# DLRM tower on one core: tables loaded as seven consecutive rows per partition, and the split's raw operand read from PSUM

### Which function is being tuned?

```python
e = jnp.stack([tbl_0[ids[:, 0]], tbl_1[ids[:, 1]], ..., tbl_25[ids[:, 25]]], axis=1)   # (2048, 26, 128)
T = jnp.concatenate([r_dense[:, None, :], e], axis=1)                                   # (2048, 27, 128)
Z = jnp.einsum('bnd,bmd->bnm', T, T)
iu0, iu1 = jnp.triu_indices(27, k=1)
h = jnp.concatenate([Z[:, iu0, iu1], r_dense], axis=1)                                  # 351 + 128 = 479
h = jnp.maximum(h @ W_top1 + b_top1, 0.0)                                               # 512
h = jnp.maximum(h @ W_top2 + b_top2, 0.0)                                               # 256
y = h @ W_top3                                                                          # 1
```

### What does the change do?

A table's rows 0 to 895 are now loaded with rows 7p to 7p+6 on partition p (one run of 3584 bytes), where before partition p had rows p, 128+p, ... (runs of 512 bytes); the last 104 rows lie as before, and the row numbers that VectorE compares with are made to match. ScalarE, after the rounded part of a piece, copies the piece in two halves into the two PSUM buffers `zps`, and VectorE subtracts from those in two instructions. A half is copied when the same half of the piece before has been subtracted. A stage buffer is free for the next load when it has been copied to PSUM. The products of the first pass wait until the last piece is split; the zeroing of `zps` at the start is gone. In the order of the loads, ids of the second and third table and tile 1's ids and dense rows now come between the first tables; VectorE makes three comparisons and three splits in another order at the start.

```diff
--- before.py
+++ after.py
@@ -75,6 +75,8 @@
     GT = P // GROUP
     TC = STAGE // P
     ROWS = [tables[f].shape[0] for f in TABLED]
+    FULL = min(ROWS) // P
+    assert FULL == max(ROWS) // P == TC - 1
     SLOTS = NT // 2
 
     ids_t = ids.rearrange("(t p) f -> t p f", p=P)
...
@@ -257,12 +260,17 @@
 
         @block.sync
         def _(sp):
+            def load_idx(i, k):
+                sp.dma_start(idx[:, k, :], ids_t[bass.ds(TILES * i + k, 1), :, :].rearrange("a p f -> p (a f)")
+                             ).then_inc(idx_ready[k], 16)
+
+            def load_dense(i, k):
+                sp.dma_start(emb[:, k, 0, :], dense_t[bass.ds(TILES * i + k, 1), :, :].rearrange("a p d -> p (a d)")
+                             ).then_inc(dense_ready[k], 16)
+
             def load_tile(i, k):
-                t = TILES * i + k
-                sp.dma_start(idx[:, k, :], ids_t[bass.ds(t, 1), :, :].rearrange("a p f -> p (a f)")
-                             ).then_inc(idx_ready[k], 16)
-                sp.dma_start(emb[:, k, 0, :], dense_t[bass.ds(t, 1), :, :].rearrange("a p d -> p (a d)")
-                             ).then_inc(dense_ready[k], 16)
+                load_idx(i, k)
+                load_dense(i, k)
 
             def load_ids_wide(i, t):
 
@@ -274,24 +282,19 @@
                              ids_rows[t:t + 1, bass.ds(i * NS, NS)].to_broadcast([P, NS])
                              ).then_inc(ids_wide_loaded[t % SLOTS], 16)
 
-            load_tile(0, 0)
-            for t in range(BUFS):
-                load_ids_wide(0, t)
-            load_tile(0, 1)
-            for t in range(BUFS, SLOTS):
-                load_ids_wide(0, t)
+            load_idx(0, 0)
+            load_ids_wide(0, 0)
             sp.wait_ge(stage_zero, len(stage))
             for n, (kind, x) in enumerate(PIECES):
                 if piece_before(n) is not None:
-                    sp.wait_ge(piece_lo, piece_before(n) + 1)
+                    sp.wait_ge(piece_raw, 2 * piece_before(n) + 2)
                 loaded, to = stage_loaded[STAGE_OF[n]], stage[STAGE_OF[n]]
                 if kind == "table":
-                    full, rows = ROWS[x] // P, tables[TABLED[x]]
-                    view = to.rearrange("p (c d) -> p c d", d=P)
-                    sp.dma_start(view[:, 0:full, :], rows[0:full * P, :].rearrange("(c p) d -> p c d", p=P)
+                    rows = tables[TABLED[x]]
+                    sp.dma_start(to[:, 0:FULL * P], rows[0:FULL * P, :].rearrange("(p c) d -> p (c d)", c=FULL)
                                  ).then_inc(loaded, 16)
-                    if ROWS[x] > full * P:
-                        sp.dma_start(view[0:ROWS[x] - full * P, full, :], rows[full * P:ROWS[x], :]
+                    if ROWS[x] > FULL * P:
+                        sp.dma_start(to[0:ROWS[x] - FULL * P, FULL * P:], rows[FULL * P:ROWS[x], :]
                                      ).then_inc(loaded, 16)
                 elif kind == "w2":
                     sp.dma_start(to.rearrange("p (c o) -> p c o", o=H2), w2.rearrange("(c p) o -> p c o", p=P)
@@ -299,7 +302,16 @@
                 else:
                     sp.dma_start(to.rearrange("p (c o) -> p c o", o=H1), w1[:, x:x + WPC, :]
                                  ).then_inc(loaded, 16)
-                if len(stage) <= n < len(stage) + NT - SLOTS:
+                if n == 0:
+                    for t in range(1, BUFS):
+                        load_ids_wide(0, t)
+                elif n == 1:
+                    load_dense(0, 0)
+                    load_tile(0, 1)
+                elif n == 2:
+                    for t in range(BUFS, SLOTS):
+                        load_ids_wide(0, t)
+                elif len(stage) <= n < len(stage) + NT - SLOTS:
                     load_ids_wide(0, n - len(stage) + SLOTS)
 
             sp.dma_start(w3s[:], w3).then_inc(small_loaded, 16)
@@ -368,6 +380,12 @@
 
         def piece_loaded(n):
             return 16 * sum(piece_dmas(*PIECES[x]) for x in range(n + 1) if STAGE_OF[x] == STAGE_OF[n])
+
+        def half_piece(e):
+            return slice(e * STAGE // 2, (e + 1) * STAGE // 2)
+
+        def raw_half(e):
+            return zps[e][:, :, :].rearrange("p g m -> p (g m)")
 
         def piece_split(kind, x):
             if kind == "table":
@@ -393,7 +411,10 @@
                         ).then_inc(gathered[k][g], 16)
 
             nc.gpsimd.memset(ident[:], 0.0).then_inc(consts_zero, 1)
-            nc.gpsimd.iota(row_of_int[:], pattern=[[P, TC]], base=0, channel_multiplier=1).then_inc(consts_made, 1)
+            nc.gpsimd.iota(row_of_int[:, 0:FULL], pattern=[[1, FULL]], base=0, channel_multiplier=FULL
+                           ).then_inc(rows_counted, 1)
+            nc.gpsimd.iota(row_of_int[:, FULL:TC], pattern=[[P, TC - FULL]], base=FULL * P, channel_multiplier=1
+                           ).then_inc(rows_counted, 1)
             pool.wait_ge(consts_zero, 1)
             nc.gpsimd.affine_select(out=ident[:], in_=ident[:], compare_op=ALU.not_equal, fill=1.0, base=0,
                                     pattern=[[-1, P]], channel_multiplier=1).then_inc(consts_made, 1)
@@ -470,7 +491,10 @@
             def piece_to_lo(n):
                 hi, lo = piece_split(*PIECES[n])
                 dve.wait_ge(piece_hi, n + 1)
-                nc.vector.tensor_tensor(lo, stage[STAGE_OF[n]], hi.bitcast(F32), ALU.subtract).then_inc(piece_lo, 1)
+                for e in range(2):
+                    dve.wait_ge(piece_raw, 2 * n + e + 1)
+                    nc.vector.tensor_tensor(lo[:, half_piece(e)], raw_half(e), hi[:, half_piece(e)].bitcast(F32),
+                                            ALU.subtract).then_inc(piece_lo, 1)
 
             def one_pass(i, mlp, last):
                 for t in range(BUFS, NT):
@@ -481,7 +505,7 @@
                     for n in range(NT, len(PIECES)):
                         piece_to_lo(n)
 
-                    dve.wait_ge(piece_lo, len(PIECES))
+                    dve.wait_ge(piece_raw, 2 * len(PIECES))
                     nc.vector.memset(zs[:, 0, :], 1.0).then_inc(bias_step, 1)
                     dve.wait_ge(bias_step, 1)
                 if not i_is(i, 0):
@@ -506,17 +530,18 @@
                     split_h1(i, 1)
                     split_zs(PASSES)
 
-            for e in range(2):
-                nc.vector.memset(zps[e][HALF // 2:HALF, :, :], 0.0).then_inc(zps_zero, 1)
             for piece in stage:
                 nc.vector.memset(piece[:, min(ROWS) // P * P:], 0.0).then_inc(stage_zero, 1)
 
-            dve.wait_ge(consts_made, 2)
+            dve.wait_ge(rows_counted, 2)
             nc.vector.tensor_copy(row_of[:], row_of_int[:]).then_inc(rows_made, 1)
             dve.wait_ge(rows_made, 1)
-            for t in range(BUFS):
-                make_onehot(0, t)
-                piece_to_lo(t)
+            make_onehot(0, 0)
+            make_onehot(0, 1)
+            piece_to_lo(0)
+            make_onehot(0, 2)
+            piece_to_lo(1)
+            piece_to_lo(2)
             one_pass(0, mlp=False, last=False)
             with dve.Fori(LAG, PASSES - 1) as i:
                 one_pass(i, mlp=True, last=False)
@@ -587,7 +612,12 @@
 
             def piece_to_hi(n):
                 act.wait_ge(stage_loaded[STAGE_OF[n]], piece_loaded(n))
-                nc.scalar.copy(piece_split(*PIECES[n])[0], stage[STAGE_OF[n]]).then_inc(piece_hi, 1)
+                raw = stage[STAGE_OF[n]]
+                nc.scalar.copy(piece_split(*PIECES[n])[0], raw).then_inc(piece_hi, 1)
+                for e in range(2):
+                    if n > 0:
+                        act.wait_ge(piece_lo, 2 * n + e - 1)
+                    nc.scalar.copy(raw_half(e), raw[:, half_piece(e)]).then_inc(piece_raw, 1)
 
             def take_mlp(i, what):
                 if what[0] == "l1":
@@ -673,7 +703,7 @@
                 ps = open_bank(i, ("look", t))
                 pe.wait_ge(onehot_made, NT * i + t + 1)
                 if i_is(i, 0):
-                    pe.wait_ge(piece_lo, t + 1)
+                    pe.wait_ge(piece_lo, 2 * t + 2)
                 for c in range(TC):
                     kk = min(P, ROWS[t] - c * P)
                     for h in range(2):
@@ -685,6 +715,8 @@
                 e, nth = u % 2, (k * UNITS + u) // 2
                 if not (isinstance(i, int) and i == 0 and nth == 0):
                     pe.wait_ge(z_taken[e], ZU * i + nth)
+                else:
+                    pe.wait_ge(piece_lo, 2 * len(PIECES))
                 for g in range(UNIT):
                     s = (u * UNIT + g) * GROUP
                     for h in range(2):
@@ -784,8 +816,7 @@
                         layer(i, what)
 
 
-            pe.wait_ge(consts_made, 2)
-            pe.wait_ge(zps_zero, 2)
+            pe.wait_ge(consts_made, 1)
 
             one_pass(0, mlp=False, last=False)
             with pe.Fori(LAG, PASSES - 1) as i:
```

(3 more changed lines are left out.)

### What does the profiler show before the change?

One profiled execution on the slowest core, in us unless ns is written; L12 is line 12 of the kernel. 1 busy time (PEld: TensorE's weight loads), 2 busy tenths in 40 slices (PEclk: granted clock), 3 DMA queues, 4 the chain that ended last, 5 costly groups with the idle time before them and its releaser, 6 DMA issues.

```text
span 385.6 us, 10690 instructions
## 1 busy us (share of the span) xinstructions
PE 332.4 (86%) x4208; PEld 317.0 (82%) x4208; DVE 236.8 (61%) x173; ACT 152.5 (40%) x254; POOL 257.1 (67%) x269
## 2 busy tenths in 40 slices
PE   0178659499999999999999999999999999998665
PEld 0177558399989998999899998999899989988564
DVE  4299967278736964597449771986369735941110
ACT  1176543234245424534443425442454245344212
POOL 5788887777777777777777776777677767701200
PEclk9999998889999999999999999999999999999969
DMA  2999645546347652567246624666265627501300
GB/s 73 247 276 259 208 101 92 179 100 116 86 77 207 126 108 59 174 154 99 79 145 177 98 89 95 186 125 102 66 201 129 113 60 166 147 22 48 105 2 0
DMA packets 50015, 47.22 MB, mean 122 GB/s; under 512 B 21100, under 2 KB 43908, under 8 KB 49998
## 3 DMA queue, kind: packets, MB, share of 16 engines
q1 hardware_dynamic: 41598, 29.89, 34.3%
q0 software_dynamic: 8384, 17.09, 16.2%
q10 hardware_dynamic: 16, 0.01, 0.0%
HBM read 38.09 MB, written 8.86 MB: 122 GB/s over the span
## 4 chain that ended last, share of the span: by engine, by line
PE 72%; POOL 11%; DMA 5%; issue 5%; ACT 4%; SPq 2%; DVE 1%; POOLq 0%
PE ring L680 35%; PE zps L692 14%; POOL emb L390 11%; PE ring L669 7%; PE ring L698 6%; PE ring L699 5%; PE ring L700 5%; DMA emb<-tbl,idx 3%; ACT xt L537 2%; DMA bounce<-zb 1%; SPq L234 1%; DMA idx<-ids 1%; SPq L242 1%; DMA zs<-bounce 0%; ACT xt L548 0%
## 5 line engine op out<-in xcount | busy, mean ns | idle before, releaser
L390 POOL DMA_INDIRECT emb<-tbl,idx x256 | 252.7, 987 | 84.1 <-issue 75.9
L439 DVE TENSOR_TENSOR onehot<-ids_wide,row_of 128x2048 fp32r<-128x2048 int32 x80 | 179.7, 2281 | 41.4 <-PE ring L680 38.0
L680 PE MATMUL ring<-onehot,table 128*128 128x256 f32 (+1 forms) x1280 | 164.2, 289 | 25.6 <-DVE table L473 19.2
L680 PEld LDWEIGHTS ring<-onehot,table 128*128 128x128 f32 (+1 forms) x1280 | 159.4, 196 | 27.3 <-issue 20.2
L548 ACT COPY xt<-ring 128x256 f32<-128x256 f32 x80 | 55.1, 688 | 86.6 <-PE ring L680 86.4
L692 PEld LDWEIGHTS zps<-xt 128*54 128x54 f32 x2048 | 55.2, 132 | 11.3 <-issue 5.9
L692 PE MATMUL zps<-xt 128*54 128x54 f32 x2048 | 58.6, 217 | 5.3 <-ACT xt L537 3.7
L537 ACT COPY xt<-ring 128x512 f32<-128x512 f32 (+1 forms) x80 | 44.7, 642 | 10.4 <-PE ring L669 10.1
L425 DVE COPY zb<-zps 118x432 f32<-118x432 f32 x32 | 19.3, 603 | 46.6 <-PE zps L692 46.6
L669 PE MATMUL ring<-ident,emb 128*128 128x128 f32 x272 | 36.6, 278 | 10.0 <-DMA emb<-tbl,idx 9.7
L698 PE MATMUL ring<-zs_hi,w_hi 117*128 117x256 f32 (+2 forms) x128 | 38.2, 298 | 5.5 <-DVE zs_lo L467 4.8
(11 more groups left out here) (34 smaller groups left out, 135.8 us busy)
## 6 DMA issues: line engine op xcount, KB each, us to landing
ids_wide<-ids_rows SPq DMA_DIRECT2D x80, 128.0 KB
bounce<-zb SPq DMA_DIRECT2D x32, 182.2 KB
emb<-tbl,idx POOLq DMA_INDIRECT x256
zb<-tbl SPq DMA_DIRECT2D x7, 448.0 KB
bounce<-zb SPq DMA_DIRECT2D x30, 87.8 KB
zs<-bounce SPq DMA_DIRECT2D x84, 27.0 KB
zs<-tbl SPq DMA_DIRECT2D x3, 448.0 KB
emb<-dense SPq DMA_DIRECT2D x16, 64.0 KB
```

What stands on the lines that cost most here:

```text
L390: pool.indirect_dma_start(emb[:, k, x, :], None, tables[f], bass.IndirectOffsetOnAxis(ap=idx[:, k, f:f + 1].bitcast(U32), axis=0),).then_i ...
L439: nc.vector.tensor_tensor(onehot[:, t % BUFS, :, :], ids_wide[:, t % SLOTS, :].unsqueeze(1).to_broadcast([P, TC, NS]), row_of[:].unsqueeze ...
L680: last = nc.tensor.matmul(ps[:, 0:NS], table[0:kk, t, h, c, :], onehot[0:kk, t % BUFS, c, :], start=(c == 0 and h == 0), stop=(c == TC - 1 ...
```

### What were the times without the change?

| | us |
|---|---|
| time before, median of 3 (lowest to highest) | 387.66 (387.31 to 388.59) |
| the profiled execution: its time / its span | 387.44 / 385.6 |
| busy over the span: PE, POOL, DVE, ACT | 332.4, 257.1, 236.8, 152.5 |
| chain that ended last: PE, POOL, DMA | 72%, 11%, 5% |
| stretch 0 to 40 us: PE busy | 17.99 |
| stretch 40 to 80 us: PE busy | 25.96 |
| stretch 80 to 120 us: PE busy | 39.33 |
| starts of three successive splits (L473) in the first pass | 38.25, 41.58, 44.92 |
| start of the 128 look-up matmuls of the passes 1 to 7 | 79.97, 121.04, 161.95, 202.87, 243.73, 285.56, 326.34 |

### Faster or slower?

The edit saved 2.6% of the run time.

The changed kernel takes 378.09 us (median of 4 runs, 375.9 to 379.03), the kernel before 388.12 us beside it (median of 4, 387.31 to 388.71). The ratio is 0.974, 95% interval 0.971 to 0.977: 10.0 us less. The profiled execution took 377.81 us with a span of 375.7 us, 9.63 us under the profiled execution before.

The account below looks back on a forecast made before the run. GpSimd's gathers, slowed beside splits, were taken to set the first pass's pace, with TensorE full from 80 us on. The sum was 387.7 - 9 + 0.5 for jitter = 379; predicted 379.2 us, range 376.5 to 383.

Parts of the forecast that it names:

- The delay: First pass, gathers beside splits: 50 gathers averaging 1142 ns fall to 0.94 us, 10 us less, about 9 beside splits.
- the delayed gather: First pass, GpSimd: a gather issued during a split with two SBUF operands takes 1.78 us and ends when the split ends.
- The 0.5 us that the sum added for jitter: Whole kernel: 0.5 us added for jitter in the sum 387.7 - 9 + 0.5 = 379.
- Where TensorE gets its gathers: Early second pass: gathers land at 75.25 - 9 = 66 us, and TensorE arrives at about that time.
- 3 to 4 us of an earlier start: First pass, ten tables: ScalarE copies, handovers and VectorE's period of about 3.5 us eat 3 to 4 us.
- the 51 to 53 expected: TensorE, products of pass 0: they begin at 51 to 53 us instead of 56.44.
- The early first table: Start of the kernel: table loads become long runs, so the first table comes perhaps 6 us sooner than 15.84, a guess.
- The way to slower: First pass: single raw buffer serialises ScalarE and VectorE, period about 6 us, time 395 us; chance of slower 0.04.

### Why was the prediction right?

The main cause: in the first pass, a gather that GpSimd issues while VectorE runs a split with two SBUF operands is held until that split is over (1.78 us instead of 0.94 us). Gathers run back to back there, and those of the second pass, for which TensorE waits, start when they are through. Reading one operand from PSUM takes the delay away. The numbers that show it: with the whole change except that the split reads SBUF again, the time is 386.82 us, 1.4 us under the kernel before. With the kernel before changed only so that one operand of the split lies in PSUM (it subtracts zeros there and leaves the rounded half out) and the second pass's ids are issued at 36.9 instead of 44.2 us, it is 378.09 us, 8.9 us under the kernel before; the whole change took 10.0 us off.

The Trainium skill states this in "SBUF — State Buffer", section "Who interferes with whom": "A DVE instruction with two SBUF inputs contends with a GpSimd instruction that reads SBUF" (DVE is VectorE). By that rule the split and the gather, which takes its row numbers from SBUF, get in each other's way, and the comparison, one of whose operands lies in PSUM, does not. The traces agree: 1.78 us beside the one, 0.94 us beside the other. What the reason is inside the chip, no run here shows.

Point by point:

- The delay was put at 10 us over the gathers of the first 75 us, 9 of it to be gained. Right: the mean gather went from 1142 to 948 ns and the first gather of the second pass from 52.97 to 43.71 us, 9.26 us sooner, which is what the ten gathers that began inside splits took beyond 0.945 us each. One detail of the reading was wrong: the delayed gather was said to end when the split ends. The split ran from 41.58 to 42.80 us and the gather ended at 43.62 us; it waited for the split and then took most of its usual time. The sum does not depend on it, since it used measured gather times. The 0.5 us that the sum added for jitter stands on no run.
- Where TensorE gets its gathers was put at 66 us, 9 sooner. It came at 67.33 us, 7.92 sooner: the gather left 9.63 us sooner (61.19 instead of 70.82 us in the chains of waits), but took 6.00 us to land instead of 4.30. What was lost there came back partly in the 16 look-ups behind the wait, 3.14 us instead of 3.76 (granted clock 0.62 from 68 to 71 us, where before it was 0.50 from 76.0 to 79.6 us), so that the long run of look-ups starts 8.65 us sooner. The last microsecond of the 9.63 us between the two profiled executions comes from the passes behind: one in the trace before lasted 41.83 us, where the others took 40.8 to 41.1. In that pass TensorE waited 0.70 us for a copy of ScalarE, which stood behind a conversion that had waited 1.43 us for a DMA; why that DMA came late, no run says, and the prediction had no such term.
- VectorE and ScalarE were expected to lose 3 to 4 us of an earlier start to copies, handovers and a period of 3.5 us. The period became 3.40 us, but the loss was larger: the first table came 9.6 us sooner and the last split ended only 4.2 us sooner (49.23 instead of 53.41 us), and VectorE waited 3.6 us in between for ScalarE's copies. The products still began at 50.04 us, a little before the 51 to 53 expected. None of this reached the end: TensorE was ready at 63.1 us and waited 4.23 us, where it was expected to arrive with the gathers. With the kernel before changed only in one operand of the split and the issue of the ids, TensorE came to its products 3.7 us later than in the whole change, waited for no gather, and began the long run of look-ups 1.4 us sooner.
- The early first table was put down to the long runs, by a guess of 6 us. It came 9.6 us sooner (15.84 to 6.22 us), and the reason given was wrong: with runs of 512 bytes and the rest of the change it came at 6.52 us. The load is issued at 1.68 instead of 4.99 us and stands behind only one ids load and one broadcast of ids in SyncE's list. Nor did it pay directly: layout and order without the new split gave 386.82 us against 388.2 us.
- A term was missing. The 9 us can be had only if GpSimd finds the second pass's ids when it is through. In the kernel before they were issued at 44.24 us, behind the last pieces of tables and weights, and with the delay alone removed (one operand of the split in PSUM, the ids where they were) GpSimd waited 5.32 us for them and the time was 384.24 us. In the whole change SyncE gets through its list sooner and issues them at 37.56 us, without a wait of GpSimd. Both parts of the change help there: with the new layout and order but the old split they went out at 39.38 us, with the new split but the old layout at 40.75 us, and then GpSimd waited 1.49 us for them. The prediction counted the gain as if these ids were there.
- The way to slower, a single raw buffer that makes ScalarE and VectorE take turns, did not come about: a period of 3.40 us, not 6.

The sum of 379.2 us came within 1.1 us of the 378.09 us. It stood on the right cause, and on one condition that it did not name and that the change happened to meet; that part was luck.

What stays open: whether the layout by itself adds anything. With the old layout the changed kernel took 378.87 us; against 378.09 us the intervals overlap. Nor is it shown whether the last microsecond between 8.9 and 10.0 us belongs to the change; those intervals overlap too.

### What carries over to other kernels?

When GpSimd's DMAs come with two durations, look at which VectorE instruction each of them began in, and where its operands lie; a tensor-tensor operation with one operand in PSUM can spare them. Only a stretch where GpSimd leads the chain gains by it. In the later passes of the changed kernel about one gather a pass is still delayed, and TensorE waits for none; but the margin is thin, for with the old row layout and the same split one such gather of 1.83 us lay on the chain that ended in a wait of TensorE for gathers, 1.38 us at 109 us. And before counting an engine's faster end as gained, look up when its next inputs are issued: here the same split brought 4.0 us without earlier ids and 8.9 us with them, and all that was moved was a 13 KB load of ids, with 64 KB of dense rows, from the end of another engine's list.

### What did the runs show of the hardware that was not expected?

- It was not the length of the VectorE operation that decided whether a gather was held, but where its second operand lay: with a 1.22 us split on two SBUF operands a gather took 1.78 us, with a 1.21 us split on one SBUF and one PSUM operand 0.95 us.
- A gather that began inside a split on two SBUF operands ended about 0.8 us after that split (0.80 to 0.82 us in the traces of the kernel before and the changed kernel), wherever in it the gather had begun: in the kernel before, one that began 0.07 us into the split took 1.97 us (20.51 us), one 0.26 us into it 1.78 us (41.84 us), one 0.79 us into it 1.25 us (52.97 us). Only the gather of 2.92 us at 48.50 us, beside two splits in a row, ended 0.82 us after the second of them.
- A load of 13 KB of ids issued at 44.13 us let GpSimd go on only at 48.79 us, while the first such load of the kernel, issued at 0.75 us, did so at 3.48 us (both in the kernel before with one operand of the split in PSUM).
- Runs of 512 bytes delayed the first table by only 0.3 us against runs of 3584 bytes (6.52 against 6.22 us), with the same order of loads.
